# A gated cross-attention block with a routed feed-forward: fp32 queries from an unsplit x, values and mask halves moved to ACT, a bias row in place of spread biases, and new orders on every engine

## The chip, the cores and the metric

The kernel runs on the 8 cores of one Trainium2 chip. Each core computes two of the 16 batches, with no traffic between cores. The metric is the device time of the slowest core in microseconds (us). Engines: PE is TensorE (matmuls and transposes), PEld its weight loads, DVE VectorE, ACT ScalarE, POOL GpSimd; SP issues the transfers.

## The reference, cut to what matters

```python
x = x + tanh(g_xattn) * xattn(layernorm(x), ctx, mask, Wq, bq, Wk, bk, Wv, bv)
x = x + tanh(g_ffn)  * ffn(layernorm(x), ...)

# xattn: 16 heads of 16; queries 512 per batch, keys 64 per batch
q = split_heads(xq @ Wq.T + bq); k = split_heads(c @ Wk.T + bk); v = split_heads(c @ Wv.T + bv)
scores = einsum('bhqd,bhkd->bhqk', q * 0.25, k) + ((1 - mask) * -10000.0)[:, None]
out = einsum('bhqk,bhkd->bhqd', softmax(scores), v)

# ffn: D = 256, F = 1024, 8 experts, rank 4
top1 = argmax(x @ gate_W.T + gate_b)            # one expert per token
inter = relu(x @ wi_W.T + wi_b + (x @ lora_A[top1].T) @ lora_B[top1].T)
out = inter @ wo_W.T + wo_b
```

x is 16 x 512 x 256 in fp32, the mask is all ones in the drawn data. Results are wanted near fp32 precision.

## The kernel before

A core has four **units** of 256 tokens (unit 0 and 1 are one batch, 2 and 3 the other). Each unit goes through an attention chain and a feed-forward chain. Precision comes from splitting: a value is rounded to fp32r (the "high" half, made by ACT), the rest (the "low" half, made by DVE or POOL) is kept too, and a product is three fp32r matmuls, high x high, high x low, low x high.

The **attention chain** of unit n. DVE takes mean and variance (`statistics_x`), POOL the reciprocal root (`rstd_x`), ACT normalizes (`normalize_x`, tile `xn`), PE transposes (`turn_x`), ACT and DVE split the turned x into `xh` and `xl` (`split_x`), PE makes the queries with three matmuls for each (`queries`, L659 to L661), ACT and DVE split them (`split_queries`: `qh`, `ql`). PE then makes rough scores in two tiles of tokens (`scores_for_max`: mask L685, products L690), DVE takes the negative maxima (`maxima`, L1050), PE turns them (`turn_max`, L701), the exact scores are built in transposed form from the mask (`score_bias`, L710), the products (`scores`, L722) and the maxima (`less_maxima`, L732), ACT takes the exponentials (`probabilities`), PE multiplies with the values (`values`, L747), ACT copies (`context_out`), PE turns (`turn_context`, L758), DVE normalizes and adds x (`attended`).

The **feed-forward chain**: `turn_x1`, `split_x1`, `gate` (L778), DVE picks the expert (`routing`), `turn_lowrank`, then eight hidden tiles (`hidden_base`: L806 to L808, six matmuls a tile; `hidden_lowrank`: L816, one; `hidden` is both), ACT and DVE split them (`hiddens`), 48 matmuls of `output` (L834 to L836), DVE adds into x1, SP stores.

**What sets the order.** Nothing is scheduled by a tool: on each engine the calls are written out one after the other at the end of its block, and each engine works them strictly in that order, with semaphores between engines. SP issues all loads on one queue in written order, each with its own semaphore. PSUM is two sets of four banks; `ATT` says which set a unit's attention uses, `FFN` which its feed-forward uses, and `set_free` waits for the last reader of a bank.

Places that the change touches. The biases of the values and of the output arrive spread over the 128 partitions by transfers (`load_value_bias` into `bv_b`, `load_output_bias` into `wob_b`). The values come out of PSUM on DVE (`values_bias`, `values_out`, L1012 and L1021): each `vv` is values times tanh(g) plus the bias. `queries(1)` waits for that, because the values sit in the bank that it writes:

```python
if n == 1:
    pe.wait_ge(v_done, 2 * NB)
```

In `scores_for_max` units 0 and 1 take the mask as one matmul over 128 rows (both halves of the mask), units 2 and 3 as two matmuls over 64 rows each, on different rows of the array (`bT` and its copy `bT2`). The query weights are split too (`wq`, from `wq_raw`, `queries_weight_high` on ACT and `queries_weight_low` on DVE). The gate weights are centred by DVE (`gate_weight`), from column means that PE makes (`gate_means`). `keep_warm` is a run of matmuls on a tile of ones whose results nobody reads.

Of the kernel before, what the change touches and what calls it, by code (L numbers as in the profile page):

```python
# [19 lines left out]
P = 128  # L20
# [45 lines left out]
def build(nc, x, kbundle, maskT, wqT, pack, wvT, bv, wiT, woT, lowT, wo_b, y):  # L66
    with ExitStack() as ctx:
# [6 lines left out]
        def sem(name):  # L74
# [5 lines left out]
        wq_raw, wv_raw = sb("wq_raw", [P, KT, D]), sb("wv_raw", [P, KT, D])  # L80
# [4 lines left out]
        bv_b, wob_b = sb("bv_b", [P, D]), sb("wob_b", [P, D])  # L85
        wi_raw, wo_raw = sb("wi_raw", [P, KT, F]), sb("wo_raw", [P, FT, D])
# [3 lines left out]
        wq = sb("wq", [P, 2, KT, D], F32R)  # L90
# [3 lines left out]
        gc = sb("gc", [P, KT, GW])  # L94
# [10 lines left out]
        ones32, mean_of = sb("ones32", [P, PR]), sb("mean_of", [P, P])  # L105
# [8 lines left out]
        xh, xl = sb("xh", [P, 2, KT, T], F32R), sb("xl", [P, 2, KT, T], F32R)  # L114
# [20 lines left out]
        k_in, q_in, pack_in, v_in, bv_in, lb_in, wo_in, wob_in = (  # L135
            sem(n) for n in ("k_in", "q_in", "pack_in", "v_in", "bv_in", "lb_in", "wo_in", "wob_in"))
# [7 lines left out]
        tanh_done, bv_done, bq_done, wob_done = (sem(n) for n in ("tanh_done", "bv_done", "bq_done", "wob_done"))  # L144
        g_full, gc_done, gA_hi, gA_done, gb_done = (sem(n) for n in ("g_full", "gc_done", "gA_hi", "gA_done", "gb_done"))
        wq_hi, wq_done, wi_hi, wi_done, wo_hi, wo_done = (sem(n) for n in ("wq_hi", "wq_done", "wi_hi", "wi_done", "wo_hi", "wo_done"))
# [7 lines left out]
        xT_full, xh_done, xl_done = Events(sem("xT_full")), Events(sem("xh_done")), Events(sem("xl_done"))  # L154
# [81 lines left out]
        v_ps = banks[1][1][:, 0:D]  # L236
        g_ps = banks[0][2][:, 0:GW]
# [12 lines left out]
        def _(sp):  # L250
# [19 lines left out]
            def load_value_bias():  # L270
                sp.dma_start(bv_b[:, :], bv.partition_broadcast(P)).then_inc(bv_in, DMA)
# [11 lines left out]
            def load_output_weights():  # L283
                sp.dma_start(wo_raw[:, :, :], woT.rearrange("p (k n) -> p k n", k=FT)).then_inc(wo_in, DMA)

            def load_output_bias():
                sp.dma_start(wob_b[:, :], wo_b.partition_broadcast(P)).then_inc(wob_in, DMA)
# [937 lines left out]
```

## Time and profile before

| | us |
|---|---|
| median of 3 runs | 117.63 (117.19 to 118.09) |
| the profiled execution: its time | 116.3 |
| its span on core 7, the slowest (first to last instruction) | 114.6 |
| spans of the 8 cores | 111.8 to 114.6 |

| engine | busy us | share |
|---|---|---|
| PE | 102.2 | 89% |
| PEld | 90.0 | 79% |
| DVE | 65.4 | 57% |
| ACT | 47.6 | 42% |
| POOL | 35.4 | 31% |

How to read it: times in the trace count from the start of the span, which is 1.7 us shorter than the execution's time. Matmuls are pipelined, so the mean duration of one is longer than the distance from one to the next; a stream is priced by distances. In the chain of waits each piece is start, length, what. A granted clock of 1.00 is 2.4 GHz, 0.50 is 1.2 GHz.

### The profile page before, as it was taken

The page shows a single profiled execution, that of the slowest core. Times are in us where ns is not written, and L with a number is a line of the kernel's source. Part 1 is how long each engine was busy: PE and PEld are TensorE (multiplying, and loading weights), DVE is VectorE, ACT ScalarE, POOL GpSimd, SP SyncE. Part 2 cuts the span into 40 slices and gives each one's busy share as a digit, 9 for nine tenths or more (in the row PEclk, how much of TensorE's full clock was granted, in tenths as well). Part 3 has the DMA queues.
Part 4 walks back from the last instruction along what each step waited for, and adds up shares of the span by engine and source line. Part 5 has one row for each costly group of instructions (what it writes and reads, how often), then busy time and mean ns, then how long its engine had stood idle before and what let it go on. Part 6 is the DMA issues. An engine that isn't in the chain of part 4 may idle for free.

```text
span 114.6 us, 2494 instructions; the slowest of 8 cores (111.8 to 114.6 us)
## 1 busy us (share of the span) xinstructions
PE 102.2 (89%) x991; PEld 90.0 (79%) x991; DVE 65.4 (57%) x180; ACT 47.6 (42%) x90; POOL 35.4 (31%) x90
## 2 busy tenths in 40 slices
PE   4826979999695796999999999999999999999990
PEld 4615866677353795897979999988989999999990
DVE  3336679995089893874038864960818755407211
ACT  4143978418955953245730345053440720124200
POOL 6637502898207924904000060050000640000000
PEclk9995589999999869999999999999999999999999
DMA  2886799730000000000010100000101000101011
GB/s 72 133 274 159 198 344 277 179 137 3 6 0 0 3 0 0 6 0 0 6 46 0 46 0 6 0 0 0 49 3 46 0 6 3 46 0 46 6 46 46
DMA packets 3304, 6.27 MB, mean 55 GB/s; under 512 B 502, under 2 KB 1782, under 8 KB 3164
## 3 DMA queue, kind: packets, MB, share of 16 engines
q1 hardware_dynamic: 3292, 6.10, 19.0%
q8 instruction: 8, 0.13, 0.5%
q14 instruction: 4, 0.03, 0.1%
HBM read 5.05 MB, written 1.05 MB: 53 GB/s over the span
## 4 chain that ended last, share of the span: by engine, by line
PE 78%; DMA 9%; ACT 4%; SPq 3%; DVE 2%; issue 2%; DVEq 0%; ACTq 0%
DMA bv_b<-bv 9%; PE ps L834 7%; PE ps L806 7%; PE ps L807 7%; PE ps L808 7%; PE ps L836 7%; PE ps L835 7%; PE ps L710 4%; PE ps L816 4%; PE ps L685 4%; PE ps L758 4%; PE ps L722 3%; PE ps L747 3%; PE ps L690 2%; PE ps L637 2%; PE ps L701 2%
## 5 line engine op out<-in xcount | busy, mean ns | idle before, releaser
L806 PE MATMUL ps<-x1h,wi 128*128 128x256 f32 x64 | 19.2, 300 | 0.0
L834 PE MATMUL ps<-wo,hh 128*128 128x256 f32 x64 | 18.8, 293 | 0.0
L807 PE MATMUL ps<-x1l,wi 128*128 128x256 f32 x64 | 18.7, 292 | 0.0
L808 PE MATMUL ps<-x1h,wi 128*128 128x256 f32 x64 | 18.5, 290 | 0.0
L836 PE MATMUL ps<-wo,hl 128*128 128x256 f32 x64 | 18.0, 281 | 0.0
L835 PE MATMUL ps<-wo,hh 128*128 128x256 f32 x64 | 17.9, 280 | 0.0
L543 ACT ACTIVATE hh<-ps 128x512 fp32r<-128x512 f32 x16 | 9.5, 599 | 13.4 <-PE ps L816 13.3
L1117 DVE SCALAR_TENSOR_TENSOR x<-ps,rt,x 128x256 f32<-128x256 f32 x8 | 3.9, 483 | 18.1 <-PE ps L836 18.1
L1110 DVE SCALAR_TENSOR_TENSOR hl<-ps,hh 128x512 fp32r<-128x512 f32 x16 | 10.8, 686 | 4.9 <-ACT hh L543 4.9
L806 PEld LDWEIGHTS ps<-x1h,wi 128*128 128x128 f32 x64 | 12.8, 200 | 0.1
L808 PEld LDWEIGHTS ps<-x1h,wi 128*128 128x128 f32 x64 | 12.8, 201 | 0.0
L807 PEld LDWEIGHTS ps<-x1l,wi 128*128 128x128 f32 x64 | 12.8, 200 | 0.0
L834 PEld LDWEIGHTS ps<-wo,hh 128*128 128x128 f32 x64 | 12.1, 188 | 0.7 <-issue 0.4
L835 PEld LDWEIGHTS ps<-wo,hh 128*128 128x128 f32 x64 | 12.1, 189 | 0.0
L836 PEld LDWEIGHTS ps<-wo,hl 128*128 128x128 f32 x64 | 12.0, 188 | 0.0
L525 ACT ACTIVATE pT<-ps 128x512 f32<-128x512 f32 x16 | 8.5, 604 | 5.5 <-PE ps L732 5.5
L1050 DVE TENSOR_REDUCE nm<-ps 128x8 f32<-128x512 f32 x16 | 10.1, 683 | 0.8 <-PE ps L690 0.7
L386 POOL TENSOR_SCALAR ve<-mv 128x2 f32<-128x2 f32 x4 | 0.9, 222 | 30.8 <-DVE mv L1071 30.8
L413 POOL TENSOR_TENSOR x<-x,wob_b 128x256 f32<-128x256 f32 x8 | 5.7, 735 | 10.6 <-PE ps L637 10.6
L816 PE MATMUL ps<-ucT,loraB 102*128 102x256 f32 x32 | 8.5, 292 | 0.0
L530 ACT ACTIVATE cT<-ps 128x512 f32<-128x512 f32 x8 | 4.4, 602 | 6.3 <-PE ps L747 6.3
L637 PE MATMUL ps<-ident,xn 128*128 128x128 f32 x16 | 3.2, 335 | 3.6 <-ACT xn L503 3.6
(136 smaller groups left out, 222.3 us busy)
## 6 DMA issues: line engine op xcount, KB each, us to landing
xt<-x SPq DMA_DIRECT2D x4, 256.0 KB, 6.1
wi_raw<-wiT SPq DMA_DIRECT2D x2, 512.0 KB, 10.4
wo_raw<-woT SPq DMA_DIRECT2D x1, 1024.0 KB, 15.7
y<-x SPq DMA_DIRECT2D x8, 128.0 KB, 1.7
lb_raw<-lowT SPq DMA_DIRECT2D x1, 408.0 KB
kb_raw<-kbundle SPq DMA_DIRECT2D x1, 384.0 KB, 6.3
wq_raw<-wqT SPq DMA_DIRECT2D x1, 256.0 KB, 6.8
wv_raw<-wvT SPq DMA_DIRECT2D x1, 256.0 KB, 7.0
```

Source lines behind the costliest of these rows:

```text
L413: pool.tensor_tensor(x1[:, f, t, :], x1[:, f, t, :], wob_b[:, :], ALU.add).then_inc(x1b_done.sem, 1)
L525: act.activation(pT[:, a % 2, i, :, :], pairs_of(score_ps(a, i)), ACT.Exp).then_inc(pT_done.sem, 1)
L543: act.activation(hh[:, 2 * i:2 * i + 2, :], pairs_of(hidden_bank(f, i)), ACT.Relu).then_inc(hh_done.sem, 1)
L806: pe.matmul(out, wi[:, 0, k, c], x1h[:, f % 2, k, :], start=k == 0, stop=False)
L807: pe.matmul(out, wi[:, 0, k, c], x1l[:, f % 2, k, :], start=False, stop=False)
L808: pe.matmul(out, wi[:, 1, k, c], x1h[:, f % 2, k, :], start=False, stop=False)
L816: last = pe.matmul(hidden_ps(f, i), loraB[0:LK, i * P:(i + 1) * P], ucT[0:LK, f % 2, :], start=False, stop=True)
L834: pe.matmul(o, hh[:, i, c], wo[:, i, 0, :], start=i == 0, stop=False)
L835: pe.matmul(o, hh[:, i, c], wo[:, i, 1, :], start=False, stop=False)
L836: last = pe.matmul(o, hl[:, i, c], wo[:, i, 0, :], start=False, stop=i == FT - 1)
L1050: dve.tensor_reduce(nm[:, u, t, 0:H].rearrange("p (g a h) -> p a g h", g=KT, a=2)[:, a, :, :], smax_ps(u, i)[:, :].rearrange("p (g h k) -> ...
L1110: dve.scalar_tensor_tensor(hl[:, 2 * i:2 * i + 2, :], pairs_of(hidden_bank(f, i)), 0.0, hh[:, 2 * i:2 * i + 2, :].bitcast(F32), ALU.max, A ...
```

## The change

1. **Queries.** `split_x` is gone, with `xh`, `xl`, the split `wq` and its two makers. ACT copies the turned x to `xT` (`turned_x`), and PE makes the queries in fp32, one matmul per product (which the machine runs as two passes). The factor 0.25 is put into the reciprocal root on POOL.
2. **Values.** ACT brings them out (`values_out`); the bias comes in as one row of 1 KB, and PE adds it with a one-row fp32 matmul. `queries(1)` no longer waits for `v_done`; `scores_for_max` of unit 1 does.
3. **Biases.** The output bias is the last 256 columns of one bundle with the output weights.
4. **Gate weights.** PE subtracts the mean by itself (four small fp32 matmuls in place of two, with `less_mean`), ACT and DVE split the result.
5. **Masks.** Units 0 and 1 take them as two 64-row matmuls too; ACT makes both halves for both batches. The low half is waited for only in `score_bias`.
6. **Warm matmuls.** 14 at the start in place of 7, and 3 more ahead of `queries(0)`.
7. **Orders.** All five engines' lists are new. The loads begin x 0, mask 0, pack, keys, x 1; x 3 comes before the feed-forward weights; the output bundle is ahead of `wi` 1. On PE the attention of units 2 and 3 moves ahead of most of the feed-forward.

```diff
             def queries(n):
                 if n == 0:
-                    pe.wait_ge(wq_done, 1)
+                    pe.wait_ge(q_in, DMA)
                 if n == 1:
-                    pe.wait_ge(v_done, 2 * NB)
+                    pe.wait_ge(gA_done, 1)
...
-                        pe.matmul(out, wq[:, 0, k, c], xh[:, n % 2, k, :], start=k == 0, stop=False)
-                        pe.matmul(out, wq[:, 0, k, c], xl[:, n % 2, k, :], start=False, stop=False)
-                        last = pe.matmul(out, wq[:, 1, k, c], xh[:, n % 2, k, :], start=False, stop=k == KT - 1)
+                        last = pe.matmul(out, wq_raw[:, k, c], xT[:, n % 2, k, :], start=k == 0, stop=k == KT - 1)
...
             def batch_values():
...
                 for k in range(KT):
-                    last = pe.matmul(v_ps, ctx_raw[:, k, :], wv_raw[:, k, :], start=k == 0, stop=k == KT - 1)
-                last.then_inc(v_full, 1)
+                    pe.matmul(v_ps, ctx_raw[:, k, :], wv_raw[:, k, :], start=k == 0, stop=False)
+                pe.wait_ge(bv_in, DMA)
+                pe.wait_ge(clear_done, 7)
+                pe.matmul(v_ps, ones_row[:, :], bv_row[:, :], start=False, stop=True).then_inc(v_full, 1)
...
                         if u == 1:
                             pe.wait_ge(kl_done, KT)
+                            pe.wait_ge(v_done, 2 * NB)
...
-                        r = slice(0, P) if u < PARTS else slice(a * SK, (a + 1) * SK)
-                        mask = bT2 if u >= PARTS and a == 1 else bT
+                        r = slice(a * SK, (a + 1) * SK)
+                        mask = bT2 if a == 1 else bT
...
             def load_value_bias():
-                sp.dma_start(bv_b[:, :], bv.partition_broadcast(P)).then_inc(bv_in, DMA)
+                sp.dma_start(bv_row[:, :], bv).then_inc(bv_in, DMA)
...
             load_x(0)
+            load_mask(0)
             load_pack()
+            load_keys()
             load_x(1)
-            load_keys()
-            load_x(2)
             load_query_weights()
             load_value_weights()
-            load_output_bias()
+            load_x(2)
             load_value_bias()
```

**PE at the start.** The rows of PE from its first matmul; `warm` is the tile of ones, `less_mean` and `packed` the gate weights, `xn` the normalized x, `kb_raw` keys and their weights. Before:

```order
L604 MATMUL ps<-warm 128x512 x7
L623 MATMUL ps<-packed,mean_of 128x40 x2
L637 MATMUL ps<-ident,xn 128x128 x4
L609 MATMUL ps<-kb_raw 128x128 x4
L637 MATMUL ps<-ident,xn 128x128 x4
L616 MATMUL ps<-wv_raw,kb_raw 128x256 x2
L659 MATMUL ps<-xh,wq 128x256
```

And in the changed kernel:

```order
L612 MATMUL ps<-warm 128x512 x14
L617 MATMUL ps<-kb_raw 128x128 x4
L659 MATMUL ps<-ident,xn 128x128 x4
L635 MATMUL ps<-packed,less_mean 128x40 x4
L612 MATMUL ps<-warm 128x512 x3
L672 MATMUL ps<-xT,wq_raw 128x256 x4
L659 MATMUL ps<-ident,xn 128x128 x4
L625 MATMUL ps<-wv_raw,kb_raw 128x256 x2
L628 MATMUL ps<-bv_row,ones_row 128x256
L694 MATMUL ps<-both,bT 128x512 x2
L699 MATMUL ps<-km,qh 128x256 x4
```

The keys come first, the queries of unit 0 before x 1 is turned, and the rough scores of unit 0 (L694) stand ahead of the queries of unit 1; before, 24 query matmuls of both units stood between the values (L616) and the first rough scores (L685).

**PE between the attention of unit 1 and the first low-rank matmul.** `cT` is the context that is turned, `x` the new x1, `gA` the gate. Before:

```order
L758 MATMUL ps<-ident,cT 128x4x32 x8
L747 MATMUL ps<-pT,vv 32x256 x16
L637 MATMUL ps<-ident,xn 128x128 x4
L758 MATMUL ps<-ident,cT 128x4x32 x8
L637 MATMUL ps<-ident,x 128x128 x4
L632 MATMUL ps<-wi_raw,ones 32x256 x8
L778 MATMUL ps<-gA,x1h 128x80
```

And in the changed kernel, from the same turned context of unit 0 on:

```order
L769 MATMUL ps<-ident,cT 128x4x32 x8
L672 MATMUL ps<-xT,wq_raw 128x256 x4
L758 MATMUL ps<-pT,vv 32x256 x16
L694 MATMUL ps<-both,bT 128x512 x2
L699 MATMUL ps<-km,qh 128x256 x4
L649 MATMUL ps<-ident,x 128x128 x4
L694 MATMUL ps<-both,bT 128x512 x2
L699 MATMUL ps<-km,qh 128x256 x4
L769 MATMUL ps<-ident,cT 128x4x32 x8
L644 MATMUL ps<-wi_raw,ones 32x256 x8
L710 MATMUL ps<-ident,nm 32x128 x8
L721 MATMUL ps<-bT,both 128x512 x4
```

Queries, rough scores, maxima and exact scores of unit 2 now stand ahead of the first gate; before, they came after it, between the hidden tiles of unit 0.

**ACT at the start.** `packed` is the gates (tanh), `bT` the mask halves. Before:

```order
L454 ACTIVATE hot<-hots 128x256
L503 ACTIVATE xn<-xt,sh,ri 128x256 x2
L478 ACTIVATE packed<-packed 128x2
L503 ACTIVATE xn<-xt,sh,ri 128x256 x2
L460 ACTIVATE kh<-ps,packed 128x128
L464 ACTIVATE wq<-wq_raw 128x512
L508 ACTIVATE xh<-ps 128x512
L460 ACTIVATE kh<-ps,packed 128x128
```

And in the changed kernel:

```order
L511 ACTIVATE xn<-xt,sh,ri 128x256 x2
L523 ACTIVATE qh<-ps,packed 128x256 x2
L516 ACTIVATE xT<-ps 128x512
L453 ACTIVATE hot<-hots 128x256
L471 ACTIVATE vv<-ps,packed 64x8x16 x4
L511 ACTIVATE xn<-xt,sh,ri 128x256 x2
L523 ACTIVATE qh<-ps,packed 128x256 x2
```

These seven rows are x 1 normalized, queries 0 split, x 1 copied, the values brought out, x 2 normalized and queries 1 split; the values (L471) now stand in ACT's row between two steps of the attention chain.

## Rows read from the trace of the kernel before

**Rows 1.** Stages of core 7: length, busy us (count) per engine, clock, DMA.
```profile
18.50:28.40 9.90, 9.90 (x132) 6.27 (x131) 8.82 (x21) 5.57 (x10) 8.38 (x9) 1.00 0.51 134
28.40:38.80 10.40, 7.32 (x117) 4.84 (x113) 6.64 (x18) 7.70 (x16) 4.41 (x14) 1.00 0.01 2
38.80:45.80 7.00, 6.10 (x41) 5.83 (x40) 4.49 (x16) 4.06 (x8) 3.43 (x8) 0.76 0.00 0
45.80:112.00 66.20, 66.11 (x660) 62.04 (x658) 34.81 (x91) 20.50 (x39) 10.72 (x23) 1.00 0.05 15
```
**Rows 2.** Spans and granted clocks of two cores.
```profile
core 2: 111.8 us, clock 0.967
...
core 7: 114.6 us, clock 0.953
```
**Rows 3.** Timeline, the first low-rank matmul of core 7 and of core 2.
```profile
45.79 0.38 PE L816 MATMUL ps<-ucT,loraB 102*128 102x256 f32 x1
43.04 0.39 PE L816 MATMUL ps<-ucT,loraB 102*128 102x256 f32 x1
```
**Rows 4.** The chain that ended last, at the start.
```profile
4.88 9.87 DMA bv_b<-bv
...
16.38 0.37 DVE vv L1021
...
16.79 0.39 PE ps L659
...
18.48 0.48 PE ps L685 x2
```
**Rows 5.** The same stretch table for 10 to 12 us.
```profile
10.00:12.00 2.00, 1.08 (x6) 0.78 (x6) 0.56 (x5) 1.63 (x4) 1.50 (x6) 0.50 0.45 58
```
**Rows 6.** DMA issues of the page: KB each, us to landing.
```profile
kb_raw<-kbundle SPq DMA_DIRECT2D x1, 384.0 KB, 6.3
wq_raw<-wqT SPq DMA_DIRECT2D x1, 256.0 KB, 6.8
```
**Rows 7.** Timeline, the fp32 matmuls of the values, core 0 and core 7.
```profile
10.99 1.03 PE L616 MATMUL ps<-wv_raw,kb_raw 128*128 128x256 f32 x4
12.42 1.91 PE L616 MATMUL ps<-wv_raw,kb_raw 128*128 128x256 f32 x4
```
**Rows 8.** Groups of instructions, costliest first: ACT, DVE and POOL prices.
```profile
L525 ACT ACTIVATE pT<-ps 128x512 f32<-128x512 f32 x16 | 8.5, 604 | 5.5 <-PE ps L732 5.5
L1050 DVE TENSOR_REDUCE nm<-ps 128x8 f32<-128x512 f32 x16 | 10.1, 683 | 0.8 <-PE ps L690 0.7
L380 POOL TENSOR_TENSOR ri<-ve,half 128x2 f32<-128x2 f32 x4 | 2.9, 720 | 0.3
```
**Rows 9.** The chain: rough scores over 128 rows (unit 1), then 64 (unit 2).
```profile
21.65 0.66 PE ps L685 x2
22.31 0.43 PE ps L690 x4
...
46.99 0.43 PE ps L685 x2
47.43 0.23 PE ps L690 x4
```
**Rows 10.** The chain: a hidden matmul at the low and the high clock.
```profile
40.24 0.21 PE ps L806
...
46.17 0.12 PE ps L806
```
**Rows 11.** The chain: pieces of unit 2's attention inside the dense stage.
```profile
51.40 0.47 PE ps L710 x2
...
52.45 0.58 PE ps L637 x4
...
54.66 0.32 PE ps L834
...
58.14 1.02 PE ps L747 x32
...
62.65 0.87 PE ps L758 x8
```

More of the change, by code:

```diff
@@ L104, in build @@
         hots, hot = sb("hots", [P, KT, 2]), sb("hot", [P, KT, 2, SK], F32R)
-        ones32, mean_of = sb("ones32", [P, PR]), sb("mean_of", [P, P])
+        ones32, ones_row = sb("ones32", [P, PR]), sb("ones_row", [1, P])
+        less_mean = sb("less_mean", [P, 2, P])
         warm = sb("warm", [P, 512], F32R)
@@ L579, in _ @@
[L579 to L590 removed]
+            split_queries(3)
+            hiddens(0, 0, 1, 2)
+            split_x1(1)
+            hiddens(0, 3)
             maxima_rows(3)
@@ L642, in turn_x @@
                     pe.wait_ge(ident_done, 1)
-                xn_done.wait(pe, n)
                 set_free(pe, ATT_AFTER[n], 0)
-                for k in range(KT):
-                    last = turn(turned_ps(n)[:, k * T:(k + 1) * T], xn, k)
+                for t in range(NT):
+                    xn_done.wait(pe, n, t)
+                    for k in range(KT):
+                        last = pe.transpose(turned_ps(n)[:, k * T + t * P:k * T + (t + 1) * P], xn[:, t, k * P:(k + 1) * P], ident[:, :])
                 last.then_inc(xT_full.sem, 1)
@@ L857, in _ @@
             turn_max(1)
-            score_bias(1, 3, 0, 1, 2)
+            score_bias(1, 3, 0, 1)
+            values(0)
+            score_bias(1, 2)
             scores(1, 0)
+            turn_x(2)
             scores(1, 1)
             less_maxima(1)
-            values(0)
             turn_context(0)
+            queries(2)
             values(1)
-            turn_x(2)
+            scores_for_max(2, 0)
+            turn_x1(0)
+            scores_for_max(2, 1)
             turn_context(1)
-            turn_x1(0)
             weight_sums()
+            turn_max(2)
+            score_bias(2, 3, 0, 1, 2)
+            scores(2, 0)
+            scores(2, 1)
+            less_maxima(2)
             gate(0, 0, 1)
-            hidden_base(0, 0, 2, 4)
-            queries(2)
+            hidden_base(0, 0, 2)
+            values(2)
+            hidden_base(0, 4)
+            turn_x(3)
             turn_lowrank(0)
-            scores_for_max(2, 0)
+            turn_context(2)
+            queries(3)
             hidden_lowrank(0, 0)
             hidden(0, 1)
-            scores_for_max(2, 1)
             hidden_lowrank(0, 2)
@@ L879, in _ @@
             hidden_lowrank(0, 4)
-            hidden(0, 5, 6, 7)
-            score_bias(2, 3, 0)
-            turn_max(2)
+            hidden(0, 5, 6)
+            scores_for_max(3, 0, 1)
             turn_x1(1)
-            score_bias(2, 1, 2)
-            scores(2, 0)
-            scores(2, 1)
-            less_maxima(2)
+            hidden(0, 7)
             output(0, 0, 0, 1, 2, 3)
+            turn_max(3)
+            score_bias(3, 3, 0)
             gate(1, 0)
+            score_bias(3, 1, 2)
+            gate(1, 1)
+            scores(3, 0)
+            scores(3, 1)
+            less_maxima(3)
             output(0, 0, 4, 5, 6, 7)
-            values(2)
-            gate(1, 1)
-            output(0, 1, 0, 1, 2, 3, 4, 5, 6, 7)
-            turn_context(2)
+            output(0, 1, 0, 1, 2, 3)
+            values(3)
+            output(0, 1, 4, 5)
             turn_lowrank(1)
-            turn_x(3)
-            hidden_base(1, 0, 2, 4)
+            output(0, 1, 6, 7)
+            hidden_base(1, 0)
+            turn_context(3)
+            hidden_base(1, 2, 4)
             hidden_lowrank(1, 0)
```

344 lines of the change are left out of this document (154 added, 190 removed).

## The prediction

> **What bounds the kernel now.** I read the table of stages first, then the spans of the cores, then the chain of waits. The table says that PE is the bound, but not everywhere: from 45.8 us to 112.0 us it is busy for 66.1 of 66.2 us at the full clock, and from 18.5 to 28.4 for all of it; between lie 10.4 us with 7.3 busy and 7.0 us with 6.1 busy at a mean clock of 0.76 [rows 1]. The spans differ by 2.8 us between core 2 and core 7 [rows 2]. The timeline shows where: the first low-rank matmul starts at 43.04 us on core 2 and at 45.79 on core 7, and from there both need 68.8 us (111.8 - 43.04, 114.6 - 45.79) [rows 2, 3]. So everything after it is a fixed amount of PE work, and all that can vary lies ahead of it. The chain of waits shows what starts late: the spread value bias takes 9.87 us from issue to landing, until 14.75; DVE brings the values out until 16.75; only then does PE begin the queries of unit 1 at 16.79, and the rough scores of unit 0 come behind them at 18.48 [rows 4]. DVE, ACT and POOL are not full in the dense stage (34.8, 20.5 and 10.7 of 66.2 us) [rows 1], so taking work from them brings nothing there.
>
> I split the span into three parts: up to the first rough scores, from there to the first low-rank matmul, and the rest. All sums are for core 7's span of 114.6 us, which belongs to an execution of 116.3 us; the median of the runs, 117.63, is 1.3 above that one. The saving found in the span is taken from the median.
>
> **Part one, to the first rough scores (18.48 before).** Removed: the wait for the bias and DVE's value pieces ahead of `queries(1)`; DVE's and ACT's split of x and of wq. The two spread transfers cost more than their bytes: while they run, from 10 to 12 us, the engines of the DMA move 58 GB/s at a share of 0.45 [rows 5]. Without them all later loads come sooner.
>
> Added or moved, on PE in order. Keys landed 6.3 us after their issue [rows 6], behind and with 943 KB; now they are the fourth load with 815 KB up to and with them, and I put them at 7.5. An fp32 pass of 256 columns takes 0.217 us at the high clock: core 0's four values matmuls last 1.03 with a drain of 0.16, and core 7's last 1.91, at the low one [rows 7]. Two passes make a product. Keys are 8 passes of 128 columns, 0.9, to 8.4. Turned x 0.5, gate 8 tiny passes 0.6, three warm matmuls of 512 columns 0.65: 10.1. The query weights, 6.8 us after an issue [rows 6], are in by then. Queries 0: 8 passes x 0.217 = 1.7, to 11.8. Turned x 1, 0.7 with its wait for ACT, 12.5. Values with the bias row: 6 passes, 1.3, to **13.8**. Beside it ACT must normalize x 1 before it splits queries 0, and that hangs on POOL's reciprocal root (0.72 us alone [rows 8], about 1.6 with its neighbours) after x 1 has landed at about 8.5; my layout ends that split at 13.1, so 0.7 us of cover is all there is. The bias row, 1 KB behind x 2, has to be in by 13.4; if it came at the 14.75 of before, the cost would be 1.4.
>
> The page FP8 and Floating Point Precision of the Trainium skill, section TensorE Precision Notes, says that true fp32 takes four passes through the array; at 0.12 us for each pass of 256 columns that would be 1.9 us for a unit's queries in place of the 1.7 from rows, and the sum would rise by 0.6 us, three units lying behind the first scores. The measured distance decides.
>
> **Part two, from there to the first low-rank matmul.** PE's work in it, each from a row:
> - what filled 28.4 to 38.8 before (values and turned contexts of two units, two turned x, weight sums, gate), 7.3 [rows 1], plus the same for unit 2 and x 3: values 1.0, context 0.9, turned x 0.5 [rows 11]: 9.7;
> - rough scores, six tiles. A tile costs 1.09 with the mask on 128 rows and 0.66 on two times 64 [rows 9], so the four tiles of units 0 and 1 fall by 1.7 us together, and six cost 4.0;
> - score chains of three units: 18.5 to 28.4 held four dear tiles (4.4) and two chains, so 2.75 a chain, 8.3;
> - queries 1, 2 and 3 in fp32, 1.7 each: 5.2;
> - three hidden tiles, 18 matmuls of 0.12 at the high clock [rows 10]: 2.2.
>
> Together 29.4: with no idle PE it ends at 43.2. Idle is the unknown. Laid end to end with ACT's and DVE's pieces (an exponential 8.5/16 = 0.53, a maximum 0.68 [rows 8]) it is 0.7 us; that is the lower bound. The upper bound is what before shows for the same kinds of handover, 3.1 + 0.9 = 4.0 [rows 1]. I take **2.2**, above the layout, because ACT's row leaves little slack: it was busy 17.3 us from 18.5 to 45.8 [rows 1], and has now unit 2's exponentials (2.1), contexts (1.1), the values (1.4) and a mask half (0.7) on top, in strict order, and whatever slips there moves the contexts, x 3 and the queries behind it. The first low-rank matmul then comes at 13.8 + 29.4 + 2.2 = **45.4** against 45.8, but with much more done.
>
> **Part three, the rest.** Of the 68.8 us those pieces of unit 2 and 3 drop out that now stand earlier: one rough tile 0.66 [rows 9], maxima and scores 54.66 - 51.40 - 0.58 = 2.7, values 1.0, context 0.9, turned x 0.5 [rows 11], queries 12 x 0.12 = 1.4 [rows 10]: 7.1. I went through the new order there: `hiddens` has its bank read before the next tile needs it, POOL's last low half of wo is done about 2 us before PE asks for it, the end (output of unit 3, one DVE piece, one store) is unchanged. So 61.7, hidden by nothing and delayed by nothing.
>
> **Sum.** 45.4 + 61.7 = 107.1 us of span, 7.5 less. By cause: start earlier 4.7, less 1.7 since queries 1 now come behind it; idle 4.0 to 2.2, 1.8; 16 hidden matmuls that ran at 0.21 in place of 0.12, 1.5 [rows 10]; masks 1.7; fp32 in queries 2 and 3, minus 0.6. That makes 7.4. Median: 117.6 - 7.5 = **110.1**. Edits costed at nothing: ACT's values and masks, POOL's `less_mean` and `ones_row` (under 0.5 us on POOL, ahead of x 0's statistics), DVE's relief. ACT's 2.1 us of new pieces are covered only by PE's work in part two; uncovered they cost all of it. The output bundle ahead of `wi` 1 costs nothing as long as `wi` 1 is in before ACT asks for it, in my layout at 31 us, over 10 us after the loads should be through.
>
> **Rivals.**
> - *Denser than taken* (0.14): idle at the 0.7 of the layout. 108.6; with x 1 and keys half a microsecond earlier, 108.1. For it: PE had no idle at all from 18.5 to 28.4 [rows 1].
> - *The start does not come* (0.14): x 1, now fifth, or the bias row lands late, or PE runs keys and queries 0 at the low clock, where a pass costs double [rows 7]: 3 us late, 113.1. Against it: 14 warm matmuls and the early keys leave PE idle for little over 1 us, where it was 2.7.
> - *ACT takes PE's place in part two* (0.14): idle stays at 4.0 or a little over. 111.9 to 112.5. For it: ACT's load above.
> - *A new wait in the dense stage* (0.05): `output` waits for POOL's wo, or a gate for DVE's split; 3 to 6 us, 113 to 116.5.
> - *Slower, by the clock* (0.03): in part two PE falls to the low clock and stays there. A microsecond of work then costs 0.8 more, so it decides from 9.4 us of such work on; with 12 us of it, 119.7. Core 7 had the low clock over the values [rows 7] and again over 16 hidden matmuls [rows 10] after PE had waited. Against it: part two is to be busier than before. The page TensorE: Matmul & The Clock Gate, Part 1, says that the halved clock is the state after idleness and sustained work lifts it. By that rule, the trace agrees: the dense stage is at 1.00 throughout.
>
> **How the numbers follow.** The forecast (109.0 to 111.4) has 0.50. The range must hold 8 in 10: 107.8 takes in the dense rival, 114.0 the late start and ACT; beyond lie the new wait's worse half, the clock and what I have not thought of. About 1% is what a measurement of this kernel can tell from no change: faster by more (under 116.45) 0.92, within 0.05, slower 0.03.
>
> **What would show the steps right or wrong.** In the changed kernel: rough scores of unit 0 near 13.8 (part one); mask and products of a tile at 0.66 for units 0 and 1; a unit's queries at 1.7 us; the first low-rank matmul near 45.4; from it to the end 61.7 on all cores; clock at 1.00 from 13.8 on. Wrong would be: PE waiting in part two for exponentials or contexts for more than 4 us, or any idle above 0.5 us behind the first low-rank matmul.

## The result, and the profile after

The changed kernel takes 109.23 us (median of 4 runs, 108.88 to 110.48) against 117.75 for the kernel before, run beside it: ratio 0.931 (0.921 to 0.941). I had forecast 110.1.

The profiled execution took 110.48 us. Its spans by core (columns: span, mean granted clock):

```profile
core 4: 106.0 us, clock 1.000
core 5: 108.8 us, clock 0.984
```

Seven cores lie between 106.0 and 107.1; core 5 is alone. The timeline of PE says where it parts from core 4 (columns: start, length, engine, line, what; in brackets the idle time before). Core 4, then core 5:

```profile
1.51 5.42 PE L612 MATMUL ps<-warm 128*128 128x512 f32 x14 [1.51 <-DVE warm L974]
6.76 1.05 PE L617 MATMUL ps<-kb_raw 128*128 128x128 f32 x8
8.31 0.84 PE L659 MATMUL ps<-ident,xn 128*128 128x128 f32 x4 [0.49 <-ACT xn L511]
10.57 1.89 PE L672 MATMUL ps<-xT,wq_raw 128*128 128x256 f32 x8
14.32 0.50 PE L694 MATMUL ps<-both,bT 64*128 64x512 f32 x2
```

```profile
8.62 2.04 PE L617 MATMUL ps<-kb_raw 128*128 128x128 f32 x8 [1.89 <-DMA kb_raw<-kbundle]
...
13.27 1.89 PE L672 MATMUL ps<-xT,wq_raw 128*128 128x256 f32 x8
17.02 0.51 PE L694 MATMUL ps<-both,bT 64*128 64x512 f32 x2
```

On core 4 the keys are there when the warm matmuls end. On core 5 PE waits 1.9 us for them, until 8.62, and then the same eight passes last 2.04 us in place of 1.05. The keys of core 7 come nearly as late, and there the passes stay short (core 0 is alike, with a wait of 1.80):

```profile
8.46 1.16 PE L617 MATMUL ps<-kb_raw 128*128 128x128 f32 x8 [1.75 <-DMA kb_raw<-kbundle]
...
15.23 0.51 PE L694 MATMUL ps<-both,bT 64*128 64x512 f32 x2
```

From the keys to the first rough scores (L694) it is 6.77 us on core 7 and 8.40 on core 5. The table of stages of core 5 (columns as in [rows 1]) gives the clock:

```profile
8.62:11.30 2.68, 2.68 (x13) 2.68 (x13) 1.50 (x8) 0.94 (x3) 0.41 (x2) 0.51 1.02 336
11.30:17.02 5.72, 5.72 (x31) 4.62 (x31) 2.35 (x10) 3.44 (x8) 4.80 (x10) 0.93 1.04 333
17.02:47.88 30.86, 30.17 (x393) 22.38 (x393) 22.49 (x58) 24.82 (x48) 12.80 (x26) 1.00 0.10 28
47.88:106.50 58.62, 58.20 (x546) 56.26 (x544) 30.79 (x83) 16.97 (x32) 12.14 (x24) 1.00 0.05 17
```

The granted clock of 0.51 is the lower of the two levels, 1.2 GHz, after the wait; from 17.02 on it is the full 2.4 GHz. Core 7 is at 1.00 from 8.6 us on. Where [rows 1] had 10.40 us with 7.32 busy and 7.00 with 6.10, there are now 30.86 us with 30.17 busy. All of PE's waits in that part are one row of the view of waits (core 5; columns: what waits for what, us in total, times, longest):

```profile
PE ps L710 <- DVE nm L1041: 0.6, 1, 0.6
```

The three parts, from the timelines of all eight cores. Part one ends at the first rough scores, part two at the first low-rank matmul, part three is the rest of the span.

| kernel | part one | part two | part three | median us | ratio to before |
|---|---|---|---|---|---|
| before | 17.1 to 18.5 | 25.8 to 27.5 | 68.75 to 68.84 | 117.75 | 1 |
| changed | 14.3 to 15.3, 17.0 | 30.85 to 30.89 | 60.76 to 60.97 | 109.23 | 0.931 (0.921 to 0.941) |
| changed, again | 14.3 to 15.6 | 30.86 to 30.89 | 60.8 to 60.9 | 110.91 | 0.927 (0.918 to 0.935) |
| masks over 128 rows | 14.3 to 15.9 | 32.57 to 32.60 | 60.82 to 60.96 | 111.23 | 0.942 (0.936 to 0.948) |
| spread biases | 15.0 to 17.6 | 30.85 to 30.90 | 60.77 to 60.97 | 112.24 | 0.946 (0.939 to 0.953) |
| split queries | 15.1 to 17.4 | 31.18 to 31.23 | 60.60 to 60.85 | 111.14 | 0.938 (0.930 to 0.946) |
| 7 warm matmuls | 14.7 to 19.4 | 30.85 to 30.89 | 60.78 to 60.94 | 112.64 | 0.956 (0.950 to 0.961) |
| 22 warm matmuls | 15.0 to 16.1 | 30.86 to 30.90 | 60.78 to 61.10 | 109.62 | 0.938 (0.932 to 0.944) |
| keys second | 14.1 to 14.6 | 31.51 to 33.93 | 60.76 to 60.91 | 111.15 | 0.952 (0.946 to 0.957) |
| keys second, 22 warm | 14.8 to 16.1 | 31.5 to 33.9 | 60.78 to 61.0 | 110.19 | 0.946 (0.937 to 0.955) |
| four switches more | 14.1 to 15.8 | 30.86 to 30.90 | 62.92 to 63.06 | 111.23 | 0.953 (0.948 to 0.958) |
| code new, orders old | 23.5 to 24.6 | 25.9 to 29.0 | 69.0 to 69.3 | 123.70 | 1.048 (1.041 to 1.055) |
| the same, revised | 18.3 to 22.1 | 27.4 to 32.1 | 69.0 to 69.2 | 124.86 | 1.061 (1.053 to 1.069) |
| before, linear biases | 16.0 to 17.9 | 25.8 to 29.1 | 68.7 to 68.9 | 116.43 | 0.984 (0.976 to 0.992) |

The kernel before had medians of 118.06 to 118.41 beside the later ones. The median is over all runs of a kernel, while the ratio leaves out disturbed runs, such as the profiled ones of the last two kernels and the four of the changed kernel's second comparison in which a core was held up. Parts two and three hardly vary from core to core, so a trace tells differences of 0.1 us there. Part one varies by up to 5 us. The median of runs holds what the slowest core lost in it.

### The profile page after: what moved, and what is told of

Same layout as the page of the kernel before. It is cut to its first block, busy times and chain, and to the rows that moved or that the text cites. A ratio compares the mean times of both kernels' runs of the same rounds, so it can differ in the third digit from the quotient of the medians.

```text
span 108.8 us, 2497 instructions; the slowest of 8 cores (106.0 to 108.8 us)
## 1 busy us (share of the span) xinstructions
PE 102.0 (94%) x991; PEld 89.8 (83%) x991; DVE 60.5 (56%) x168; ACT 49.9 (46%) x95; POOL 35.8 (33%) x92
## 3 DMA queue, kind: packets, MB, share of 16 engines
HBM read 4.92 MB, written 1.05 MB: 55 GB/s over the span
## 4 chain that ended last, share of the span: by engine, by line
PE 87%; DMA 6%; DVE 3%; SPq 1%; issue 0%
PE ps L817 7%; PE ps L845 7%; PE ps L819 7%; PE ps L818 7%; PE ps L846 7%; PE ps L847 7%; PE ps L672 7%; DMA kb_raw<-kbundle 6%; PE ps L721 4%; PE ps L758 4%; PE ps L827 4%; PE ps L769 4%; PE ps L733 3%; PE ps L694 2%; DVE nm L1041 2%; PE ps L659 2%
## 5 line engine op out<-in xcount | busy, mean ns | idle before, releaser
L817 PE MATMUL ps<-x1h,wi 128*128 128x256 f32 x64 | 18.6, 291 | 0.0
L845 PE MATMUL ps<-wo,hh 128*128 128x256 f32 x64 | 18.3, 286 | 0.0
L551 ACT ACTIVATE hh<-ps 128x512 fp32r<-128x512 f32 x16 | 9.6, 598 | 18.7 <-PE ps L827 18.5
L819 PE MATMUL ps<-x1h,wi 128*128 128x256 f32 x64 | 18.0, 281 | 0.0
L818 PE MATMUL ps<-x1l,wi 128*128 128x256 f32 x64 | 17.9, 280 | 0.0
L846 PE MATMUL ps<-wo,hh 128*128 128x256 f32 x64 | 17.9, 279 | 0.0
L847 PE MATMUL ps<-wo,hl 128*128 128x256 f32 x64 | 17.9, 279 | 0.0
L817 PEld LDWEIGHTS ps<-x1h,wi 128*128 128x128 f32 x64 | 12.1, 189 | 0.4 <-issue 0.4
L818 PEld LDWEIGHTS ps<-x1l,wi 128*128 128x128 f32 x64 | 12.1, 189 | 0.0
L819 PEld LDWEIGHTS ps<-x1h,wi 128*128 128x128 f32 x64 | 12.0, 188 | 0.0
L1108 DVE SCALAR_TENSOR_TENSOR x<-ps,rt,x 128x256 f32<-128x256 f32 x8 | 3.9, 482 | 10.3 <-PE ps L847 10.1
L827 PE MATMUL ps<-ucT,loraB 102*128 102x256 f32 x32 | 8.0, 290 | 0.0
L672 PE MATMUL ps<-xT,wq_raw 128*128 128x256 f32 x32 | 7.7, 382 | 0.0
L411 POOL TENSOR_TENSOR x<-x,ob_raw 128x256 f32<-128x256 f32 x8 | 5.7, 735 | 5.8 <-PE ps L649 5.8
L612 PE MATMUL ps<-warm 128*128 128x512 f32 x17 | 6.2, 525 | 1.5 <-DVE warm L974 1.5
L396 POOL CAST uc<-mv 128x4 fp32r<-128x4 f32 x8 | 1.3, 190 | 18.6 <-PE ps L798 18.6
```

The lines of the kernel that those rows point to most:

```text
L551: act.activation(hh[:, 2 * i:2 * i + 2, :], pairs_of(hidden_bank(f, i)), ACT.Relu).then_inc(hh_done.sem, 1)
L672: last = pe.matmul(out, wq_raw[:, k, c], xT[:, n % 2, k, :], start=k == 0, stop=k == KT - 1)
L817: pe.matmul(out, wi[:, 0, k, c], x1h[:, f % 2, k, :], start=k == 0, stop=False)
L818: pe.matmul(out, wi[:, 0, k, c], x1l[:, f % 2, k, :], start=False, stop=False)
L819: pe.matmul(out, wi[:, 1, k, c], x1h[:, f % 2, k, :], start=False, stop=False)
L827: last = pe.matmul(hidden_ps(f, i), loraB[0:LK, i * P:(i + 1) * P], ucT[0:LK, f % 2, :], start=False, stop=True)
```

## The experiments

### The start: warm matmuls, keys, and the clock

The changed kernel was run again beside the next kernels, with no edit:

> The changed kernel once more, beside the variants and on their chip, as the base for parts: first rough scores of unit 0 at 14.3 to 17 us by core, 30.9 us from there to the first low-rank matmul, 60.9 us behind it, 109 to 110 us in all.

Measured: 110.91 us, above the expected 109 to 110; six runs from 109.09 to 112.64, a scatter that the first comparison had only begun to show. Over all its runs the ratio would be 0.939 (110.91 to 118.06), not 0.927. The suspected cause of core 5's 17.0 was the low clock after the wait for keys. In the trace of this run PE waited 2.11 us for the keys on core 0 and 2.06 on core 5, longer than on core 5 above, and their passes still lasted 1.16 us. So the length of the wait alone does not tell whether the clock falls, and what does is not shown by these traces. First the number of warm matmuls at the start, 14, was cut to 7 and the three ahead of `queries(0)` went out.

```diff
             keep_warm(0, 0, 7)
-            keep_warm(0, 3, 2)
-            keep_warm(0, 3, 3)
-            keep_warm(0, 3, 2)
...
-            keep_warm(0, 3, 3)
             queries(0)
```

> The changed kernel with 7 warm matmuls at the start and none ahead of queries 0. Theory: PE then waits 2 to 4 us for the keys, falls to the low clock, and keys, queries 0, turned x 1 and the values run at it: first rough scores 1.5 to 3 us later on most cores, 111 to 112.5 us. Rival: the start is paced by loads, ACT and POOL in any case, so the clock is hidden: 109 to 109.8 us, or 0.6 us faster since the three warm matmuls ahead of queries 0 cost that much.

Measured: 112.64 us, just above the expected 111 to 112.5. The timeline of PE on its core 5:

```profile
8.45 2.07 PE L617 MATMUL ps<-kb_raw 128*128 128x128 f32 x8 [3.59 <-DMA kb_raw<-kbundle]
...
12.74 3.76 PE L672 MATMUL ps<-xT,wq_raw 128*128 128x256 f32 x8
...
18.41 0.50 PE L694 MATMUL ps<-both,bT 64*128 64x512 f32 x2
```

The wait is 3.59 us, and now queries 0 take 3.76 us too, for what took 1.89. That is the pace of the low clock, though the records give this core a granted clock of 1.00 there; on core 0, where the same queries take 3.76 us, they give 0.50. Seven of the eight cores have passes of 2.07 or 2.08 us for the keys, after waits from 1.88 us up. The warm matmuls that were taken out are worth 1.7 us of the median against the run beside it (3.4 against the first comparison). Then the other way, 22 at the start:

```diff
             keep_warm(0, 0, 7)
-            keep_warm(0, 3, 2)
-            keep_warm(0, 3, 3)
-            keep_warm(0, 3, 2)
+            keep_warm(0, 3, 15)
```

> The changed kernel with 22 warm matmuls at the start in place of 14, nothing else. The question is what the slowest core loses ahead of its first rough scores: in the changed kernel's trace core 5 has its keys only at 8.6 us, PE waited 1.9 us for them, and then keys, transposes and the gate's small matmuls ran at the low clock: first scores at 17.0, the other cores 14.3 to 15.3. Theory (the clock after a wait): 8 more warm matmuls of about 0.22 us each end near 8.5 us instead of 6.7, so no core waits long and none falls to the low clock; cores whose keys were early lose up to 1 us, but those are not the last. First scores 14.5 to 15.8 on all cores, the slowest span 107.0 to 107.8, median 108.8 to 110.5, no more than 0.5 us from the changed kernel. Rival (the keys' arrival alone is what is late, the clock does not matter): a late core stays at 16.5 to 17 and the early ones come 1 us later, so the median rises by 0.5 to 1.

Measured: 109.62 us, and all five runs between 109.28 and 109.68, with no core over 108.0 us. Of the ten runs of the changed kernel, five have a core with a mean clock of 0.984 or less that is also the longest, and these five are its five slowest (110.48 to 112.64; the median of all ten is 110.0). So this scatter comes with a core that is held up at the lower clock. The runs with 22 were on another chip than the second ones of the changed kernel, so that the chip has no part in it is not shown. In the trace, the keys of core 4 land 6.2 us after their issue, as late as on core 5 of the changed kernel, and the clock does not fall:

```profile
8.64 1.16 PE L617 MATMUL ps<-kb_raw 128*128 128x128 f32 x8 [0.47 <-DMA kb_raw<-kbundle]
...
15.41 0.50 PE L694 MATMUL ps<-both,bT 64*128 64x512 f32 x2
```

From keys to scores it is 6.77 us here, as on core 7 of the changed kernel, and 8.40 on its core 5. The theory holds, its rival (late keys alone) does not: with its keys at 8.62 and no low clock, core 5 would have had its first scores at about 15.4 (an estimate, 8.62 + 6.77) and not at 17.0. Cores with early keys pay for it, part one is 15.0 at best and not 14.3, and so the best runs are not better than the changed kernel's (109.28 against 108.88). What 22 buys is that the slow ones go.

Bringing the keys sooner instead:

```diff
             load_x(0)
-            load_mask(0)
-            load_pack()
             load_keys()
+            load_pack()
             load_x(1)
             load_query_weights()
+            load_mask(0)
...
-            bias_again(0, early_cols)
-            bias_high(0, early_cols)
             normalize_x(0)
...
             normalize_x(1)
+            bias_again(0, early_cols)
+            bias_high(0, early_cols)
             split_queries(0)
...
             gate_weight()
+            bias_low(0, early_cols)
             statistics_x(2)
```

> The changed kernel with another order of loads: x 0, keys, pack, x 1, query weights, mask 0, value weights and so on; ACT's mask halves come after x 1 is normalized and DVE's low half after the gate weights. Theory (the order of loads sets the start): keys land 1 to 1.5 us sooner (128 KB of mask and 47 KB of pack less ahead of them, at 314 GB/s 0.56 us, and less queueing), the first rough scores come 0.3 to 1.0 us earlier on the late cores, median 0.3 to 1 less than the changed kernel. Rival 1: x 1 sets the start (its statistics, root and normalization stand before the split of queries 0), so nothing is gained: first scores 14.3 to 15.5, median unchanged. Rival 2: the mask halves on ACT, now between x 1 and the split of queries 0, delay the split by 0.7 us, and the kernel is 0.3 to 0.7 slower.

Measured: 111.15 us. Part one is what was hoped, 14.1 to 14.6 on all cores, and part two gives it back, 31.5 to 33.9. The view of waits from the first scores on (core 6):

```profile
PE ps L694 <- DVE ql L1032: 1.2, 1, 1.2
PE ps L710 <- DVE nm L1041: 0.6, 1, 0.6
PE ps L694 <- ACT qh L523: 0.3, 1, 0.3
```

The mask halves, now behind x 1 on ACT and DVE, hold up the low half of queries 0 (L1032), the second rough tile waits for it, and what follows runs part of the way at the low clock (0.77 in the mean of core 6 from 14.58 to 22.00). Rival 2 was right in place, and too small: part two is 0.6 to 3 us longer. With 22 warm matmuls beside it:

> The loads' order of keys_first together with the 22 warm matmuls of warm22. Theory: with keys that land early the longer warm stretch is only a delay: keys start at about 8.5 us in place of 6.5 to 7.5, but x 0 is normalized by then too, so first scores at 14.5 to 15.5 on all cores and the median within 0.5 us of the changed kernel. Rival (keys' start is the bound of the start): 1 us later than keys_first.

Measured: 110.19 us, within the expected half microsecond of the changed kernel if its ten runs are taken (110.0), and 0.57 above 22 warm matmuls alone; the wait for `ql` stays (part two 31.5 at best). So of these starts the changed kernel's order with 22 warm matmuls is the steadiest.

### The masks

```diff
-                        r = slice(a * SK, (a + 1) * SK)
-                        mask = bT2 if a == 1 else bT
+                        r = slice(0, P) if u < PARTS else slice(a * SK, (a + 1) * SK)
+                        mask = bT2 if u >= PARTS and a == 1 else bT
```

> The changed kernel with the masks of units 0 and 1 as one 128-row matmul again. By the sum of the prediction four tiles at 1.09 in place of 0.66 us: 1.7 us more, 110.9 us. Rival, from the trace of the changed kernel: between unit 0's tiles and unit 1's maxima DVE sets the pace (its maxima stand in the chain of waits with 1.1 and 1.3 us), so that only unit 0's two tiles show, 0.8 us or less: 109.2 to 110.0 us.

Measured: 111.23 us, for an expected 110.9. Part two is 32.57 to 32.60, 1.7 more. The chain of waits, core 0:

```profile
16.68 0.66 PE ps L694 x2
17.34 0.43 PE ps L699 x4
```

and the changed kernel's, core 1:

```profile
16.02 0.24 PE ps L694 x2
16.26 0.24 PE ps L699 x4
```

That is 1.09 a tile against 0.48 for a tile that follows another, or 0.67 for a first one, whose masks take 0.43. So four tiles differ by 4 x 1.09 - 2 x (0.67 + 0.48) = 2.1 us, and not by the 1.7 of the sum. In unit 1 most of that does not show. Behind its tiles the changed kernel's chain, on the same core 1, goes through DVE's maxima:

```profile
20.93 1.16 DVE nm L1041 x2
...
22.12 1.29 DVE nm L1041 x2
...
24.77 1.02 PE ps L758 x32
```

With the masks over 128 rows PE never waits for these maxima. From the start of unit 1's tiles to the end of its turned maxima (L710) it takes 3.90 us in place of 3.66, so the dearer tiles mostly fill that wait. On the other hand the values (L758) behind them take 1.55 us in place of 1.02, as PE's weight loads wait for the exponentials. Unit 0's tiles 1.0, unit 1's 0.2, the values 0.5: the rival, that DVE sets the pace in unit 1, was right about the place. The total of 1.7 holds on all eight cores, but its agreement with the sum is luck.

### Queries in fp32 or split

```diff
+            queries_weight_high()
...
-                        last = pe.matmul(out, wq_raw[:, k, c], xT[:, n % 2, k, :], start=k == 0, stop=k == KT - 1)
+                        pe.matmul(out, wq[:, 0, k, c], xh[:, n % 2, k, :], start=k == 0, stop=False)
+                        pe.matmul(out, wq[:, 0, k, c], xl[:, n % 2, k, :], start=False, stop=False)
+                        last = pe.matmul(out, wq[:, 1, k, c], xh[:, n % 2, k, :], start=False, stop=k == KT - 1)
```

> The changed kernel with the queries from split halves again (ACT and DVE split wq, DVE splits the turned x, 12 fp32r matmuls a unit in place of 4 fp32 ones). PE's work falls by 4 x 0.3 = 1.2 us, DVE's rises by 5 x 0.7. Theory: the splits stand ahead of queries 0 and 1 and cost 0.7 to 1.5 us there, and give back 0.3 us for each later unit at most: 109.5 to 110.7 us. Rival, PE's passes alone decide: 108.0 to 108.3 us.

Measured: 111.14 us, somewhat above the expected 109.5 to 110.7; part one later by 0.8 on the best core, part two longer by 0.35, part three shorter by 0.15. A unit's queries as 12 passes take 1.42 us (29.01 to 30.43 in its chain on core 6), as fp32 1.73 (29.19 to 30.92 in the changed kernel's, core 1). PE's work falls by 0.3 a unit, and waits eat it: for unit 1 PE waits for DVE's maxima in both kernels, and turns those of unit 1 8.1 us after the first scores in both; for unit 3 it waits for the split. The chain of waits ahead of queries 3, core 6, split:

```profile
43.34 0.61 ACT xh L522
43.95 0.02 issue
43.97 0.70 DVE xl L1044
44.67 0.14 issue
44.81 0.36 PE ps L679
```

With fp32 the 0.70 of DVE is not in that path. So fp32 pays by what it takes off the path to the queries, not on PE. At the start the same shows, on the weights' side (view of waits, core 3):

```profile
PE ps L679 <- DVE wq L1040: 0.7, 1, 0.7
```

On every one of the eight cores PE waits 0.7 to 1.4 us for DVE's low half of wq before queries 0, and the changed kernel has no such wait. On core 3 queries 0 start at 11.53 and not at 10.60, within the 0.7 to 1.5 us that I expected, and the first scores come at 15.07 and not at 14.34.

### The biases

The two spread transfers were put back into the changed kernel:

```diff
-                sp.dma_start(bv_row[:, :], bv).then_inc(bv_in, DMA)
+                sp.dma_start(wob_b[:, :], wo_b.partition_broadcast(P)).then_inc(wob_in, DMA)
+                sp.dma_start(bv_row[:, :], bv.partition_broadcast(P)).then_inc(bv_in, DMA)
```

> The changed kernel with both biases spread over the partitions by transfers again (value bias used as its first row only, output bias right ahead of it, both in the place of the 1 KB row). Theory: PE reaches the bias row's matmul near 14 us, the spread bias lands near 15, and everything behind it is late by about 1 us: 110.0 to 110.6 us. Rival, the wait is hidden: within 0.3 us of the changed kernel. Second rival, the slow spread holds up x 3, mask 1 and the weights behind it until they are late too: 112 us or more.

Measured: 112.24 us (110.95 to 113.23), above the expected 110.0 to 110.6, and part one up to 17.6. The wait of the theory is there: on five cores PE waits 0.4 to 1.1 us for the bias row. But on the two latest cores (17.2 and 17.6) PE does not wait for it; they are held up as core 5 was, with waits of 2.2 us for the keys and 2.05 to 2.07 us for their passes. On one of them, core 0, the bias came only just in time for that late start. Parts two and three are unchanged, so nothing shows of the second rival, by which x 3 and the weights come late. In the kernel before, in turn, both were read linearly, as 128 ready rows:

```diff
-                sp.dma_start(bv_b[:, :], bv.partition_broadcast(P)).then_inc(bv_in, DMA)
+                sp.dma_start(bv_b[:, :], bv).then_inc(bv_in, DMA)
```

> The kernel before with both biases laid out for all 128 partitions in memory, so that the same 128 KB each land by ordinary rows in place of a spread of 1 KB. Theory: the spread itself is slow (58 GB/s from 10 to 12 us); with ordinary rows the value bias lands 2 to 3 us sooner, the wait ahead of queries 1 goes, and the first rough scores come 1 to 1.5 us earlier: 116.2 to 117.0 us. Rival: the bytes count, not the spread: no difference, 117.5 to 118.2 us.

Measured: 116.43 us, ratio 0.984 (0.976 to 0.992). The DMA issue of the core where it is soonest, core 3 (columns as in [rows 6]):

```profile
bv_b<-bv SPq DMA_DIRECT2D x1, 128.0 KB, 6.4
```

Over the eight cores the bias lands 6.4 to 8.8 us after its issue, in place of 8.8 to 10.3 (9.87 in [rows 4]), with the same bytes written. PE's longest wait for DVE's values falls from 2.5 us to 0.8. So the spreading cost 1.6 us before (118.06 - 116.43). In the changed kernel the medians differ by about 2 (112.24 - 110.0), where I had allowed 1.4 for a bias as late as before; that is a difference across comparisons, and how much of it is the late keys' is not shown.

### The orders

The changed kernel with the five lists of the kernel before:

```diff
             load_x(0)
-            load_mask(0)
             load_pack()
-            load_keys()
             load_x(1)
+            load_keys()
+            load_x(2)
             load_query_weights()
...
             turn_x(1)
             batch_values()
-            scores_for_max(0, 0, 1)
+            queries(0)
             queries(1)
+            scores_for_max(0, 0, 1)
```

> The changed kernel with the five engines' orders and the warm matmuls of the kernel before (gate weights, values and the second mask half put on ACT where their results are first needed). What stays of the change: fp32 queries, values by ACT, bias row, 64-row masks, centring by PE. My theory, the orders carry most: the start comes about 1.5 us earlier through the missing bias wait, masks give 1.7, fp32 queries of units 2 and 3 take 0.6, while the idle PE and the low clock between 28 and 46 us stay: 114.0 to 115.5 us. Rival, the local edits carry most: 110 to 112 us. Second rival, they give nothing without the orders: 117 us or more.

Measured: 123.70 us, slower than the kernel before. Of what was expected only the second rival, 117 us or more, holds. The timeline of PE, core 6:

```profile
14.53 2.04 PE L626 MATMUL ps<-wv_raw,kb_raw 128*128 128x256 f32 x4 [2.72 <-DVE kl L982]
16.51 1.22 PE L629 MATMUL ps<-bv_row,ones_row 1*128 1x256 f32 x2
17.65 5.39 PE L673 MATMUL ps<-xT,wq_raw 128*128 128x256 f32 x16
23.52 0.50 PE L695 MATMUL ps<-both,bT 64*128 64x512 f32 x2 [0.48 <-ACT qh L522]
```

Nearly all of it is in part one; parts two and three are close to those of the kernel before. The values share a bank with keys 0 and so wait for DVE's `keys_low`, which stands behind the statistics in DVE's old list (2.72 us). PE works at the pace of the low clock (2.04 us for the values where 1.03 is the high one's, though the records of this core give 1.00), and 16 fp32 passes for the queries of both units, ahead of the first scores, cost 5.39 us, where 16 x 0.217 would be 3.5. To see whether only my merging of the lists was to blame, I moved `keys_low` forward on DVE and POOL, and the mask halves and `split_queries(0)` ahead of x 2 on ACT:

```diff
+            keys_low(0)
+            keys_low(1)
+            bias_low(0, early_cols)
             statistics_x(2)
...
+            split_queries(0)
             normalize_x(2)
             values_out()
```

> The earlier run with the old orders put the keys' low half on DVE behind the statistics of x 2, and PE's value matmul waited for it 2.8 us. Here that wait is taken out: keys' low halves, the mask half and POOL's keys ahead of unit 2's statistics, the values on ACT behind queries 0's split. Else the old orders and the old count of warm matmuls with all local edits. Theory: first rough scores near 17 to 18 us, 26 us from there to the first low-rank matmul, 69 us behind it: 114 to 115.5 us. Rival: the old order of loads and ACT's row keep the start as late as before whatever the bias does: 116.5 to 118 us.

Measured: 124.86 us. Its core 6:

```profile
13.32 2.07 PE L626 MATMUL ps<-wv_raw,kb_raw 128*128 128x256 f32 x4 [1.25 <-DMA wv_raw<-wvT]
16.47 5.37 PE L673 MATMUL ps<-xT,wq_raw 128*128 128x256 f32 x16
25.94 0.50 PE L695 MATMUL ps<-both,bT 64*128 64x512 f32 x2 [2.97 <-ACT qh L522]
```

The wait for `kl` is gone, the one for the value weights stands in its place, the doubled queries stay, and unit 1 now waits 2.97 us for ACT. Both kernels missed the expectation of 114 to 115.5, by 8 and 9 us. One thing follows: with the lists of before, as I merged them, the new code is a loss. That fp32 queries want a PE that is already at the full clock is argued from their 5.4 us. Whether 14 warm matmuls would have helped here was not tried; PE waits for the value weights long after them.

### The last part

Part three fell by 7.9 us, where the pieces that moved out of it add up to 7.1. Rows of the chain before (core 5) that the sum had not looked at:

```profile
44.20 0.31 PE ps L816
...
45.33 0.43 PE ps L685 x2
45.77 0.24 PE ps L690 x4
46.01 0.31 PE ps L816
...
52.76 0.23 PE ps L732 x8
52.99 0.32 PE ps L834
...
57.51 0.24 PE ps L778
```

A matmul over the full height that follows one on 32 or 64 rows takes 0.31 to 0.32 us to the next, not 0.12 (a gate matmul, L778, 0.24 and not 0.11). The test puts four groups of output matmuls into the exact scores of unit 3:

```diff
-            scores(3, 0)
-            scores(3, 1)
-            less_maxima(3)
-            output(0, 0, 4, 5, 6, 7)
+            scores(3, 0, 0)
+            output(0, 0, 4)
+            scores(3, 0, 1)
+            output(0, 0, 5)
+            scores(3, 0, 2)
+            output(0, 0, 6)
+            scores(3, 1, 0)
+            output(0, 0, 7)
+            scores(3, 1, 1, 2)
+            less_maxima(3)
```

> The changed kernel with the exact scores of unit 3 cut in pieces and four groups of output matmuls (three each) put between them, so that PE goes four times more from matmuls over 32 rows to matmuls over 128 rows; the same matmuls in all. It is to tell why the last part fell by 7.9 us where I counted 7.1. Theory: in the trace of before a matmul over 128 rows that follows one over 32 or 64 rows takes 0.31 or 0.32 us to the next in place of 0.12, and four such places went out of the last part, 4 x 0.19 = 0.8. Then here the time from the first low-rank matmul to the end rises by 4 x 0.19 = 0.8 us, from 60.85 to about 61.6, on every core, plus whatever PE waits for the exponentials of unit 3 (shown apart as idle, up to 0.8, as the scores end 1.4 us later). Rival: the 0.31 is only a matter of how ends are modelled, or part of the drain that any order has once; then PE's part stays at 60.85 plus idle.

Measured: 111.23 us, part three 62.99 in the mean of the cores for 60.84. The chain, core 4:

```profile
56.16 0.31 PE ps L846
56.47 0.12 PE ps L847
56.59 0.12 PE ps L848
56.70 0.32 PE ps L734 x4
57.02 0.32 PE ps L846
...
61.61 1.59 PE ps L759 x32
```

Of the 2.15 us more, 0.57 is the wait for the exponentials inside the values (1.59 in place of 1.02). The rest is the switches: from 55.84 to 59.99 these 24 + 8 matmuls of scores and 12 of output take 4.15 us; unmixed they are 0.91 + 0.24 (the changed kernel's chain, core 4) and 12 x 0.117, together 2.55. So 1.6 for four detours, 0.40 each: 0.20 on the way out and another 0.20 on the way in, since the four matmuls of scores on 32 rows, which run side by side, take 0.32 instead of 0.12 too. My expectation had only the way out, 0.8, and was half of what came. In the kernel before the way in lies inside the durations that the sum took, the way out does not: four of them (behind two rough tiles, the chain of scores and the values of unit 2) are 0.2 + 0.2 + 0.2 + 0.1 = 0.7, and 7.1 + 0.7 is 7.8 of the 7.9. The test shows the price; that these four places make up the difference is worked out from the rows above.

## Why the prediction was right, and where not

**The bound.** Right: PE sets the time, and all that varies lies ahead of the first low-rank matmul. From it to the end, the changed kernel has the same 60.9 us on every core and no wait.

**Part one, forecast 13.8.** Too early. The best cores, whose keys were there at the end of the warm matmuls, have 14.3: keys start at 6.76, sooner than my 7.5, but x 0 and its copy, the gate and the warm matmuls bring queries 0 to 10.57 where I had 10.1; from there to the scores it is 3.75 us and not 3.7. What failed is the step "14 warm matmuls and the early keys leave PE idle for little over 1 us": on cores 0, 5 and 7 it was 1.75 to 1.89, and the low clock after it, which I had set down as part of a rival with 0.14, came on core 5; in half of the ten runs some core was at a mean clock of 0.984 or less. It costs 1.6 us there (8.40 against 6.77 on core 7), not the 3 us of the rival. The time is that of the slowest core, so with eight cores a chance that is small for one of them had to be reckoned with.

The Trainium skill, TensorE: Matmul & The Clock Gate, Part 1, says that the clock is halved after idleness and lifted by sustained work. On core 5 the trace agrees: 2.04 us for the keys after the wait of 1.9, 1.05 without one. Waits of 1.75 and 1.80 on two cores beside it, and of 2.06 and 2.11 in the second run, left the passes at 1.16 us.

**Part two, forecast 29.4 of work and 2.2 idle.** Measured: 30.17 and 0.7, in all 30.9 for 31.6. Both terms were off, in opposite directions. The idle was that of my layout, 0.7, which I had set aside as a lower bound because ACT seemed short; ACT was busy for 24.8 of 30.9 us and held nobody up. The work was short by 0.8. Places of the kind just measured are all through this part (queries 1, behind rough tiles, take 1.93, queries 2 1.73), but I did not add them up, so that they are the cause is argued, not shown. The masks' 1.7 came out in total, but not as summed: a tile behind another is 0.48 and not 0.66, which makes 2.1 for four tiles, of which DVE's maxima hid most in unit 1.

**Part three, forecast 61.7.** Measured 60.9; the term that was mis-sized is the 7.1 of pieces, without the 0.2 us behind each.

**fp32 queries, forecast 1.7 a unit, minus 0.6 in all.** The size is right, 1.73 against 1.42. The rule that I weighed against the row, four passes for true fp32 (the Trainium skill, FP8 and Floating Point Precision, TensorE Precision Notes), would be 1.9, an estimate from it; the trace has 8 instructions of 0.217 us, 1.73 in all, and the measurement decides. The loss on PE is less than the waits of the split form, so the edit as a whole is a gain of about 0.2 in parts two and three, and of 0.8 in part one.

**Costed at nothing.** ACT's values and masks and the output bundle ahead of `wi` 1: no wait of PE names them. But the cover is thin at one place: in the order with keys second, the mask halves moved by one piece cost 0.6 to 3 us, the larger values partly through the clock.

**The sum.** Span 108.8 on core 5 of this execution, 106.0 to 107.1 on the others, against the forecast 107.1. The errors are +0.5 to +3.2 in part one, -0.7 in part two and -0.8 in part three. On the median of 109.23 they nearly cancel; it was the total that came out close, not each step.

## What to carry to other kernels

Price a reordering by what stands next to what: on PE each change between matmuls on 32 or 64 rows and matmuls on 128 rows cost 0.2 us here, so attention pieces belong together. With eight cores the start is set by the core whose transfers land last. After a wait of 1.9 us there the clock fell, which cost 1.6 us more, while waits of 1.8 to 2.1 us on other cores cost only themselves; warm matmuls up to the latest arrival are cheap cover. Code parts and orders are not to be valued apart: the same code was 7% faster with its own orders and 5% slower with the old ones.

## What was not expected of the hardware

- The change between matmuls of different height costs 0.2 us in each direction (0.31 to 0.32 us in place of 0.12), 0.4 for each of four short detours.
- Two 64-row mask matmuls of 512 columns take 0.43 us behind other work, 0.24 behind matmuls of the same height.
- Two transfers that spread 1 KB over 128 partitions cost more than two that read the same 128 KB as ready rows: ratio 0.984 in favour of the larger read, with the bias 6.4 to 8.8 us after its issue in place of 8.8 to 10.3.
- The granted clock of the records can read 1.00 while instructions last twice as long: 3.76 us for queries 0 with 7 warm matmuls on core 5, at 1.00, and on core 0, at 0.50.
